# A decoder layer on eight cores: eight bias and gamma loads and the second context's load take other places in the order of SyncE's transfers

## The chip, the cores and the metric

One Trainium2 chip; the kernel runs on all 8 of its cores, each on 4 of the 32 sequences (batches), with nothing exchanged between them. The metric is device microseconds of the slowest core, the median of several executions; lower is better.

## What is computed

One pre-norm decoder layer: causal self attention with rotary positions, cross attention to a context of 361 tokens, and a soft mixture of 8 experts. Cut to what matters:

```python
q, k, v = split_heads(x @ Wq.T), split_heads(x @ Wk.T), split_heads(x @ Wv.T)   # 16 heads of 16
q, k = _rope(q, pos), _rope(k, pos)
score = jnp.einsum('bqd,bkd->bqk', q, k)                    # then causal mask, softmax / 4, @ v, @ Wo.T
...
q = (queries @ Wq + bq); k = (keys @ Wk + bk); v = (values @ Wv + bv)   # cross attention, keys = values = ctx
out = softmax(q k / 4) @ v @ Wo + bo
...
x = x + attn(layernorm(x))
x = x + xattn(layernorm(x), ctx_1024, ctx_1024, ...)        # x: 32 x 100 x 256, ctx: 32 x 361 x 256
x = x + ffn(layernorm(x), norm_gamma, slot_norm_gamma, slot_embeds, w1, b1, w2, b2)
```

## The kernel before, in words

Each engine has its own program, written by hand, and the engines meet at semaphores. The attention part is a pipeline over the core's four batches. A table gives each small stage of each engine a place within a step and a lag in steps; `stages` (called once on each engine) sorts them by place, step after step. Step 0 of the self attention handles batch 0's scores, step 1 batch 1's, and so on; the cross attention's keys and values are made beside it, and the experts follow when all batches are through.

The change is on SyncE (SP), which issues nearly all transfers, all on one hardware queue (q1). SP's program is: first a straight list of loads (`x`, the constants, the weights of the projections, the first context `ctx_dram[0]`, then biases and gammas), then its stages, in this order for step 0:

- `load_context(1)` (L492): the second context into the tile `shared` (one buffer for all batches), once the first has been rounded and split (`ctx_rounded`, `ctx_left`).
- `s_place_q(0)` (L480): four transfers that copy the rounded queries `s_q_hi` of batch 0 into a block-diagonal tile `qm_hi`, one for each row group of 32, then four for the remainders `s_q_lo` into `qm_lo`. The first waits for `s_q_rounded` (ACT, L1204), the fifth for `s_q_left` (DVE, L949).
- `place_k(0)` (L517, L520): eight transfers of the context's keys `c_k`, behind `c_k_ready` (DVE, L1021, twice); then `place_pairs` (L510), four transfers.
- then step 1: `load_context(2)`, `s_place_q(1)`, `place_k(1)`, and so on.

TensorE (PE) works in the order of its own table and never overtakes a waiting instruction. Its scores of batch b, `s_scores(b, t)` for t = 0 to 3 (L619 adds the mask, L622 multiplies `qm_hi` by the keys), wait at t = 0 for the four transfers of `qm_hi` of that batch. DVE takes row maxima of the scores (L964), the shifted scores and their exponentials follow a step later. Near the end of step 0 DVE splits the second context (L1015) and ACT rounds batch 1's queries, for which SP's step 1 waits.

The eight biases and gammas are read much later: `b_q` first by DVE's L1043, the others by PE's `bias_values`, by POOL (L1464) and in the expert part. They count on the semaphores `biases_in` and `b2_in`.

Of the kernel before, what the change touches and what calls it, by code (L numbers as in the profile page):

```python
# [15 lines left out]
B_ALL, S, D = 32, 100, 256  # L16
B = B_ALL // CORES
# [3 lines left out]
P = 128  # L21
DC = D // P
HP = P // (2 * DK)
NT = H // HP
# [13 lines left out]
def places(labels):  # L38

    names = labels.split()  # L40
    return {name: (n + 0.5) / len(names) for n, name in enumerate(names)}


def stages(parts, first, last):


    for step in range(first, last):
        turn = [(place, stage, step - offset - lag) for offset, part in parts for stage, lag, place in part]
        for _, stage, b in sorted(turn, key=lambda t: t[0]):
            if 0 <= b < B:  # L50
                stage(b)
# [51 lines left out]
def attention_and_routing(nc, x_dram, ctx_dram, w, consts, p, x, ident, snT_store, xnT_hi, xnT_lo, xn_tokens, first):  # L103


    with ExitStack() as ctx:
# [6 lines left out]
        CONTEXT = 0  # L113
# [57 lines left out]
        b_q = sb("b_q", [S, D])  # L171
        b_k = sb("b_k", [P, KG])
        b_v = sb("b_v", [P, DC])
        b_o = sb("b_o", [S, D])
        gamma = sb("gamma", [P, D])
        slot_gamma = sb("slot_gamma", [P, D])
# [19 lines left out]
        s_q_hi = sb("s_q_hi", [P, NT, S], F32R)  # L196
        s_q_lo = sb("s_q_lo", [P, NT, S], F32R)
# [60 lines left out]
        biases_in = sem("biases_in")  # L258
# [18 lines left out]
        s_q_rounded = sem("s_q_rounded")  # L277
        s_q_left = sem("s_q_left")
        s_q_hi_placed = [sem("s_q_hi_placed0"), sem("s_q_hi_placed1")]
        s_q_lo_placed = [sem("s_q_lo_placed0"), sem("s_q_lo_placed1")]  # L280
# [10 lines left out]
        s_sT_made = sem("s_sT_made")  # L291
# [103 lines left out]
        cx = places("k0 k1 v0 v1 v2")  # L395
        xa = places("pv11 mx0 max mx1 mx2 back xn mx3 mx4 st0 mx5 mx6 st1 o q st2 pv0 pv1 mx7 mx8 st3 st4 qT pv2 mx9 mx10 pv3 st5 st6 mx11 out st7 pv4 pv5 st8 pv6 pv7 mx12 st9 mx13 slots pv8 st10 mx14 st11 mx15 pv10 pv9")
# [17 lines left out]
        def before_last(stage):  # L414

            return lambda b: stage(b) if b < B - 1 else None

        def only(batch, stage, *which):

            return lambda b: stage(*which) if b == batch else None  # L420
# [19 lines left out]
        def _(sp):  # L440
# [16 lines left out]
            sp.dma_start(w_o_raw, w["so"]).then_inc(late_in, 16)  # L457
            sp.dma_start(xw_q_raw, w["q"]).then_inc(late_in, 16)
            sp.dma_start(xw_o_raw, w["o"]).then_inc(late_in, 16)
            for dst, src in ((b_q, w["b_q"]), (b_o, w["b_o"])):  # L460
                sp.dma_start(dst[:], src.partition_broadcast(S)).then_inc(biases_in, 16)
            sp.dma_start(b_v[:], w["b_v"]).then_inc(biases_in, 16)
            sp.dma_start(gamma[:], p["gamma"].partition_broadcast(P)).then_inc(biases_in, 16)
            sp.dma_start(first["gamma_col"][:], p["gamma_col"]).then_inc(biases_in, 16)
            sp.dma_start(slot_gamma[:], p["slot_gamma"].partition_broadcast(P)).then_inc(biases_in, 16)
            sp.dma_start(first["b1"][:], p["b1"]).then_inc(biases_in, 16)
            sp.dma_start(first["b2"][:, 0, :], p["b2"][0:1, :].partition_broadcast(P)).then_inc(first["b2_in"], 16)
            sp.wait_ge(filled, Q_FILLED)

            def place(rounded, left, q_hi, q_lo, hi_placed, lo_placed, b, item, hi_free, lo_free):  # L470


                for ready, free, q, qm, slots_of, placed in ((rounded, hi_free, q_hi, qm_hi, 3, hi_placed),
                                                             (left, lo_free, q_lo, qm_lo, 2, lo_placed)):
                    if free:
                        sp.wait_ge(*free)
                    sp.wait_ge(ready, b + 1)
                    for a in range(HP):
                        rows = slice(V2 * a, V2 * a + V2)
                        sp.dma_start(qm[rows, item % slots_of, :, a, :].bitcast(F32),  # L480
                                     q[rows].bitcast(F32)).then_inc(placed[b % 2], 16)

            def s_place_q(b):
                place(s_q_rounded, s_q_left, s_q_hi, s_q_lo, s_q_hi_placed, s_q_lo_placed, b, b,
                      (s_sT_made, NT * (b - 2)) if b >= 3 else None, (s_sT_made, NT * (b - 1)) if b >= 2 else None)

            def load_context(b):
                if b:

                    sp.wait_ge(ctx_left, DC * b)  # L490
                    sp.wait_ge(ctx_rounded, DC * b)
                    sp.dma_start(context, ctx_dram[b]).then_inc(context_in, 16)  # L492

            def c_place_q(b):
                if b + 1 < B:
                    sp.wait_ge(s_sT_made, NT * (b + 2))
                else:
                    sp.wait_ge(c_sT_made, UNITS * (b + 2 - B))
                sp.wait_ge(c_q_rounded, 2 * b + 2)
                for m in range(P // KH):  # L500
                    sp.dma_start(qp(b)[0:2 * KH, 2 * m:2 * m + 2, :].bitcast(F32),
                                 c_q_hi[KH * m:KH * m + KH].rearrange("p g i s -> p (g i s)").bitcast(F32).unsqueeze(1).broadcast_to([KH, 2, KG * 2 * S])).then_inc(c_q_hi_placed[b % 2], 16)
# [30 lines left out]
            def load_w1():  # L533

                sp.wait_ge(snT_made, QUADS)
                sp.dma_start(first["w1_raw"][:], p["w1"][0]).then_inc(first["w1_in"], 16)

            stages([(0, [(s_place_q, 0, sa["k"]), (load_slots, 2, sa["mx3"])]),
                    (CONTEXT, [(load_context, -1, cx["k0"] + 0.01), (before_last(place_k), 0, cx["k1"]), (only(0, place_pairs, 1), 0, cx["k1"] + 0.027), (only(0, place_pairs, 2), 0, cx["k1"] + 0.053), (only(B - 1, place_pairs, B - 1), 2, xa["max"] + 0.001), (only(B - 1, place_k, B - 1), 2, xa["max"] + 0.001)]),
                    (CROSS, [(c_place_q, -1, xa["qT"]), (only(B - 1, load_w1), 1, xa["slots"] - 0.013)])], *STEPS)  # L540

        @block.tensor
        def _(pe):
# [349 lines left out]
            route_part = [(transpose_xn, 0, rt["xn"]), (first_logits, 0, xa["back"] + 0.001), (first_transpose, 0, xa["out"] + 0.001)]  # L893

            route_part += [(only(turn, token_logits, b), 0, place) for b, ((turn, place), _) in enumerate(FILLING)]
            pe.wait_ge(early_in[0], 2 * 16)
            pe.wait_ge(cleared, 2 + NT)
# [3 lines left out]
        def _(dve):  # L901
# [247 lines left out]
            def find_max(b):  # L1149
# [20 lines left out]
                          (normalise, -1, rt["scale"] + 0.013), (first_max, 0, xa["back"] + 0.066),  # L1170
                          (invert_first_sum, 0, xa["o"] + 0.002)]
            route_part += [(only(turn, find_max, b), 0, place) for b, (_, (turn, place)) in enumerate(FILLING)]
            stages([(0, self_part), (CONTEXT, context_part), (CROSS, cross_part), (ROUTE, route_part)], *STEPS)

# [809 lines left out]
```

## Time and profile before

| | us |
|---|---|
| runs of the kernel before | 410.13, 408.94, 408.93 (median 408.94) |
| the profiled execution | 410.29 |
| span of its slowest core (core 4) | 408.5 |
| spans of all cores | 401.3 to 408.5 |

The profiled execution's own time is 1.79 us above the span of its slowest core. The profile's rows are of core 4 where nothing else is said. A row of the timeline gives start, duration, engine, line, operation, tiles and, in brackets, how long the engine had been idle before it and what ended that; "x4" means four instructions merged. The waits view adds such idle times up by who waited for whom.

### The profile page before, as it was taken

What the parts mean: (1) busy time and instruction counts of PE and PEld (TensorE: products, weight loads), DVE (VectorE), ACT (ScalarE), POOL (GpSimd) and SP (SyncE); (2) the same over time, 40 slices, a digit from 0 to 9 for tenths busy, and PEclk for the clock granted to TensorE, in tenths of its full rate; (3) what the DMA queues carried; (4) which work ended last, traced back from release to release, by engine and by line L of the source; (5) the groups of instructions that cost most, each with busy time, mean ns of one, the idle gap of its engine ahead of it and who ended that gap; (6) DMA issues with size and microseconds to landing.
All of it is one profiled execution on the core that took longest, in us unless ns stands there. A gap on an engine that the chain in (4) does not pass through costs nothing.

```text
span 408.5 us, 7309 instructions; the slowest of 8 cores (401.3 to 408.5 us)
## 1 busy us (share of the span) xinstructions
PE 371.1 (91%) x2728; PEld 320.1 (78%) x2728; DVE 273.2 (67%) x517; ACT 219.9 (54%) x410; POOL 125.0 (31%) x160
## 2 busy tenths in 40 slices
PE   2757999889898889888999999999999999999995
PEld 1656777757676667667898998998989989989894
DVE  5627576467877778487677568666785686666734
ACT  3414354564262524735946838649468285593750
POOL 8915043166231200001061250520612505206430
PEclk9968999898898989999999999999999999999999
DMA  7895637251620200203331233032321330330001
GB/s 177 184 203 85 130 87 204 42 164 51 140 63 0 62 2 2 79 26 117 103 100 33 88 108 112 1 117 103 104 40 77 112 108 9 110 105 2 0 2 40
DMA packets 16891, 33.62 MB, mean 82 GB/s; under 512 B 7568, under 2 KB 11384, under 8 KB 14680
## 3 DMA queue, kind: packets, MB, share of 16 engines
q1 hardware_dynamic: 16344, 32.33, 29.4%
q0 software_dynamic: 512, 0.82, 0.7%
q8 instruction: 22, 0.36, 0.4%
q14 instruction: 13, 0.11, 0.1%
HBM read 23.63 MB, written 0.41 MB: 59 GB/s over the span
## 4 chain that ended last, share of the span: by engine, by line
PE 52%; DVE 1%; issue 1%
PE ex_p_e L1648 22%; PE ex_p_h L1633 22%; PE ex_p_c L1664 3%; PE ex_p_l L1596 2%; PE ex_p_x L1614 2%; PE ex_p_l L1614 2%; PE ex_p_l L1604 1%; DVE ex_slots_lo L1723 0%; DVE ex_y L1759 0%; PE ex_p_c L1658 0%; DVE x_all L1766 0%; DVE ex_eo L1755 0%; DVE ex_inv L1764 0%; DVE ex_eo L1769 0%; DVE w_store L1746 0%
## 5 line engine op out<-in xcount | busy, mean ns | idle before, releaser
L1633 PE MATMUL ex_p_h<-ex_slots_hi,w_store 128*128 128x512 f32 x256 | 79.7, 392 | 0.0
L1648 PE MATMUL ex_p_e<-ex_w_hi,ex_h_hi 128*128 128x256 f32 x256 | 72.5, 283 | 0.0
L1648 PE MATMUL ex_p_e<-ex_w_hi,ex_h_lo 128*128 128x256 f32 x256 | 71.9, 281 | 0.0
L1648 PE MATMUL ex_p_e<-ex_w_lo,ex_h_hi 128*128 128x256 f32 x256 | 71.9, 281 | 0.0
L1731 DVE TENSOR_TENSOR ex_h_lo<-ex_h,ex_h_hi 128x512 fp32r<-128x512 f32 x64 | 43.3, 697 | 21.6 <-ACT ex_h_hi L1840 21.6
L1839 ACT ACTIVATE ex_h<-ex_p_h,b 128x512 f32<-128x512 f32 x64 | 44.2, 691 | 19.7 <-PE ex_p_h L1633 14.3
L1633 PEld LDWEIGHTS ex_p_h<-ex_slots_hi,w_store 128*128 128x128 f32 x256 | 47.5, 188 | 9.2
L1633 PE MATMUL ex_p_h<-ex_slots_lo,w_store 128*128 128x512 f32 x128 | 49.9, 390 | 0.0
L1648 PEld LDWEIGHTS ex_p_e<-ex_w_hi,ex_h_hi 128*128 128x128 f32 x256 | 48.3, 189 | 0.3
L1648 PEld LDWEIGHTS ex_p_e<-ex_w_hi,ex_h_lo 128*128 128x128 f32 x256 | 48.3, 189 | 0.3
L1648 PEld LDWEIGHTS ex_p_e<-ex_w_lo,ex_h_hi 128*128 128x128 f32 x256 | 48.3, 189 | 0.0
L1840 ACT ACTIVATE ex_h_hi<-ex_p_h,b 128x512 fp32r<-128x512 f32 x64 | 43.6, 682 | 0.0
L1060 DVE TENSOR_REDUCE k_rot<-p_s 100x1 f32<-100x361 f32 x64 | 31.8, 528 | 11.4 <-PE p_s L763 9.1
L1870 POOL CAST ex_combine_hi<-ex_combine 128x400 fp32r<-128x400 f32 x8 | 4.1, 517 | 113.4 <-ACT ex_combine L1824 113.4
L1292 ACT ACTIVATE eT<-p_e 120x400 f32<-120x400 f32 (+1 forms) x48 | 22.5, 502 | 27.2 <-PE p_e L781 27.0
L1879 POOL CAST ex_eo_hi<-ex_eo 128x258 fp32r<-128x258 f32 x30 | 27.7, 923 | 26.7 <-DVE ex_eo L1755 26.7
L1755 DVE TENSOR_TENSOR ex_eo<-ex_p_e,b 128x256 f32<-128x256 f32 x32 | 13.6, 425 | 30.5 <-PE ex_p_e L1648 30.5
L1633 PEld LDWEIGHTS ex_p_h<-ex_slots_lo,w_store 128*128 128x128 f32 x128 | 24.0, 188 | 5.5
L1881 POOL TENSOR_TENSOR ex_eo_lo<-ex_eo,ex_eo_hi 128x258 fp32r<-128x258 f32 x30 | 24.1, 803 | 2.4
L1746 DVE TENSOR_TENSOR w_store<-w_raw,w_store 128x2048 fp32r<-128x2048 f32 x8 | 21.6, 2702 | 0.0
L1830 ACT ACTIVATE ex_slots_hi<-ex_p_x,gamma_col 128x512 fp32r<-128x512 f32 x8 | 5.5, 687 | 26.8 <-PE ex_p_x L1614 26.8
L1839 ACT ACT_TABLE_LOAD x8 | 10.3, 1283 | 17.8 <-PE ex_p_e L1648 17.8
(287 smaller groups left out, 826.2 us busy)
## 6 DMA issues: line engine op xcount, KB each, us to landing
w_raw<-in_ffn_w_dram SPq DMA_DIRECT2D x16, 1024.0 KB, 4.8
qm_hi<-c_q_hi SPq DMA_DIRECT2D x16, 100.0 KB, 2.6
shared<-in_ctx_t_dram SPq DMA_DIRECT2D x4, 362.0 KB, 4.7
k_store<-c_k SPq DMA_DIRECT2D x8, 181.0 KB, 3.9
b<-in_ffn_b_dram SPq DMA_DIRECT2D x8, 128.0 KB, 3.4
w_raw<-in_ffn_slots_dram SPq DMA_DIRECT2D x1, 1024.0 KB, 5.2
qm_hi<-s_q_hi SPq DMA_DIRECT2D x16, 50.0 KB, 2.5
qm_lo<-s_q_lo SPq DMA_DIRECT2D x16, 50.0 KB, 2.5
```

The source lines that it names most:

```text
L1060: dve.tensor_reduce(c_nmax[:, 3 * KH + h:3 * KH + h + 1], p_s[h % 2][0:S, 0:SC], X, ALU.max, negate=True).then_inc(c_max_ready, 1)
L1292: act.activation(eT[0:nk, u % ER].rearrange("k h q -> k (h q)"), p_e[u % 2][0:nk, 0:HP * S], ACT.Exp).then_inc(c_e_ready, 1)
L1614: mm = pe.matmul(to[:, b * P:(b + 1) * P], xn_tokens[:, b, c * P:(c + 1) * P], dispatchT[:, b, :], start=True, stop=True)
L1633: mm = pe.matmul(p_h[m % 3][:, 0:R], w[:, c, cols], a[:, c, :], start=n == 0, stop=n == 3 * DC - 1)
L1648: mm = pe.matmul(p_e[b % 2][:, 0:D], a[:, m, rows], w[:, m, :], start=m == 0 and n == 0, stop=m == HC - 1 and n == 2)
L1731: dve.tensor_tensor(h_lo[:, m, :], h[:, (HC * e + m) % 3, :], h_hi[:, m, :].bitcast(F32), ALU.subtract).then_inc(h_split, 1)
L1746: dve.tensor_tensor(first["w1_lo"][:], w1_raw[:].rearrange("p a b -> p (a b)"), first["w1_hi"][:].bitcast(F32), ALU.subtract).then_inc(w1_ ...
L1755: dve.tensor_tensor(eo[:, b, 0:D], p_e[b % 2][:, 0:D], b2[:, e % 2, :], ALU.add).then_inc(e_ready, 1)
L1839: act.activation(h[:, (HC * e + m) % 3, :], p_h[m % 3][:, 0:R], ACT.Gelu, bias=b1[:, e, m:m + 1]).then_inc(h_ready, 1)
L1840: act.activation(h_hi[:, m, :], p_h[m % 3][:, 0:R], ACT.Gelu, bias=b1[:, e, m:m + 1]).then_inc(h_ready, 1)
L1879: pool.tensor_copy(eo_hi[:, b, :], eo[:, b, :]).then_inc(eo_split, 1)
L1881: pool.tensor_tensor(eo_lo[:, b, :], eo[:, b, :], eo_hi[:, b, :].bitcast(F32), ALU.subtract).then_inc(eo_split, 1)
```

## The change

The eight loads of biases and gammas leave the straight list and become a stage of their own, `load_late`, at the end of step 0 of SP's table: behind the last `place_pairs`, ahead of step 1's `load_context(2)`. The load of the second context moves from ahead of batch 0's query placement to directly behind it. No transfer is added, removed or resized, and no other engine's code is touched.

```diff
             sp.dma_start(xw_o_raw, w["o"]).then_inc(late_in, 16)
-            for dst, src in ((b_q, w["b_q"]), (b_o, w["b_o"])):
-                sp.dma_start(dst[:], src.partition_broadcast(S)).then_inc(biases_in, 16)
-            sp.dma_start(b_v[:], w["b_v"]).then_inc(biases_in, 16)
...
-            sp.dma_start(first["b2"][:, 0, :], p["b2"][0:1, :].partition_broadcast(P)).then_inc(first["b2_in"], 16)
             sp.wait_ge(filled, Q_FILLED)
...
+            def load_late():
+
+                for dst, src in ((b_q, w["b_q"]), (b_o, w["b_o"])):
+                    sp.dma_start(dst[:], src.partition_broadcast(S)).then_inc(biases_in, 16)
...
             def s_place_q(b):
                 place(s_q_rounded, s_q_left, s_q_hi, s_q_lo, s_q_hi_placed, s_q_lo_placed, b, b,
                       (s_sT_made, NT * (b - 2)) if b >= 3 else None, (s_sT_made, NT * (b - 1)) if b >= 2 else None)
...
+                if b == 0:
+                    load_context(1)
...
-                    (CONTEXT, [(load_context, -1, cx["k0"] + 0.01), ...
+                    (CONTEXT, [(lambda b: load_context(b) if b != 1 else None, -1, cx["k0"] + 0.01), ...
+                               (only(0, load_late), 0, cx["k1"] + 0.053), ...
```

SP's order before, from the last load of weights to the first placements of step 0; a name in brackets is a semaphore that the transfer waits for:

```order
L459 DMA shared<-in_w_o_dram 128x512
L461 DMA b_q<-in_w_b_q_dram 100x256
L461 DMA b_o<-in_w_b_o_dram 100x256
L462 DMA b_v<-in_w_b_v_dram 128x2
...
L466 DMA b<-in_ffn_b_dram 128x64
L467 DMA b<-in_ffn_b_dram 128x256
L492 DMA shared<-in_ctx_t_dram 128x724 [waits ctx_rounded,ctx_left,filled]
L480 DMA qm_hi<-s_q_hi 32x4x100 [waits s_q_rounded]
L480 DMA qm_hi<-s_q_hi 32x4x100 x3
```

The same place of the changed kernel:

```order
L459 DMA shared<-in_w_o_dram 128x512
L472 DMA qm_hi<-s_q_hi 32x4x100 [waits s_q_rounded,filled]
L472 DMA qm_hi<-s_q_hi 32x4x100 x3
L472 DMA qm_lo<-s_q_lo 32x4x100 [waits s_q_left]
L472 DMA qm_lo<-s_q_lo 32x4x100 x3
L491 DMA shared<-in_ctx_t_dram 128x724 [waits ctx_rounded,ctx_left]
L522 DMA route_store<-c_k 64x1x724 [waits c_k_ready]
```

Between the last weight load and batch 0's queries nine transfers are gone; the context's load now stands behind eight placements.

SP's order at the border of step 0 and step 1 in the changed kernel (before, the third row of `place_pairs` and its partner are followed by the context's load at once):

```order
L515 DMA k_store<-route_store 16x1448 [waits filled]
L515 DMA k_store<-w_store 16x1448
L478 DMA b_q<-in_w_b_q_dram 100x256
L478 DMA b_o<-in_w_b_o_dram 100x256
...
L483 DMA b<-in_ffn_b_dram 128x64
L484 DMA b<-in_ffn_b_dram 128x256
L491 DMA shared<-in_ctx_t_dram 128x724 [waits ctx_rounded,ctx_left]
L472 DMA qm_hi<-s_q_hi 32x4x100 [waits s_q_rounded]
L472 DMA qm_hi<-s_q_hi 32x4x100 x3
```

Here the eight loads now stand ahead of the third context's load and of batch 1's queries.

## Rows read from the trace of the kernel before

**Rows 1.** The page, part 1: busy us of each engine (share of the span).

```profile
PE 371.1 (91%) x2728; PEld 320.1 (78%) x2728; DVE 273.2 (67%) x517; ACT 219.9 (54%) x410; POOL 125.0 (31%) x160
```

**Rows 2.** PE's waits over the whole span: us in total, times, longest.

```profile
PE p_s L763 <- DVE k_rot L1060: 6.3, 9, 1.1
PE p_x L566 <- DMA w_raw<-in_w_qkv_dram: 5.8, 1, 5.8
PE p_s L619 <- DMA qm_hi<-s_q_hi: 4.9, 1, 4.9
```

**Rows 3.** PE's timeline: the first scores of batch 0 and of batch 1.

```profile
19.85 0.34 PE L566 MATMUL p_x<-ident,s_xn 100*128 100x100 f32 x2
25.12 0.57 PE L619 MATMUL p_s<-mask,ident 100*100 100x400 bf16 x1 [4.93 <-DMA qm_hi<-s_q_hi]
...
42.54 0.37 PE L619 MATMUL p_s<-mask,ident 100*100 100x400 bf16 x1
```

**Rows 4.** SP's timeline: DMA issues from the first bias load to step 1.

```profile
10.89 0.44 SPq L461 DMA_DIRECT2D b_q<-in_w_b_q_dram  x1
...
15.28 1.57 SPq L467 DMA_DIRECT2D b<-in_ffn_b_dram  x1
16.97 0.78 SPq L492 DMA_DIRECT2D shared<-in_ctx_t_dram  x1
17.79 3.07 SPq L480 DMA_DIRECT2D qm_hi<-s_q_hi  x4
20.91 2.54 SPq L480 DMA_DIRECT2D qm_lo<-s_q_lo  x4
23.49 1.24 SPq L517 DMA_DIRECT2D route_store<-c_k  x2
...
30.68 0.59 SPq L510 DMA_DIRECT2D k_store<-w_store  x1
36.39 0.33 SPq L492 DMA_DIRECT2D shared<-in_ctx_t_dram  x1
36.77 2.58 SPq L480 DMA_DIRECT2D qm_hi<-s_q_hi  x4
```

**Rows 5.** ACT's and DVE's timelines: when batch 0's queries and the keys are ready.

```profile
14.65 0.50 ACT L1204 ACTIVATE s_q_hi<-p_t 128x400 fp32r<-128x400 f32 x1 [0.29 <-PE p_t L592]
...
20.65 0.60 DVE L1021 SCALAR_TENSOR_TENSOR c_k<-p_e,b_k,c_k 128x362 fp32r<-128x362 f32 x1 [1.02 <-ACT c_k L1257]
```

**Rows 6.** DMA views: queries' issue to landing to 60 us; last weight load's landing.

```profile
DMA to landing us min/median/max: 2.0/3.0/5.1
...
shared<-in_w_o_dram SPq DMA_DIRECT2D x1, 256.0 KB, 7.1
```

**Rows 7.** Core 0, PE's timeline: scores of batch 0 (first, third), of batch 1.

```profile
21.95 0.37 PE L619 MATMUL p_s<-mask,ident 100*100 100x400 bf16 x1 [1.28 <-DMA qm_hi<-s_q_hi]
...
25.97 0.34 PE L619 MATMUL p_s<-mask,ident 100*100 100x400 bf16 x1
...
37.18 0.37 PE L619 MATMUL p_s<-mask,ident 100*100 100x400 bf16 x1
```

**Rows 8.** Core 5, PE's timeline: the same three places.

```profile
23.36 0.57 PE L619 MATMUL p_s<-mask,ident 100*100 100x400 bf16 x1 [2.59 <-DMA qm_hi<-s_q_hi]
...
29.74 0.33 PE L619 MATMUL p_s<-mask,ident 100*100 100x400 bf16 x1
...
40.00 0.37 PE L619 MATMUL p_s<-mask,ident 100*100 100x400 bf16 x1
```

**Rows 9.** Core 3, PE's timeline: first scores of batch 1; its span and core 4's.

```profile
43.01 0.37 PE L619 MATMUL p_s<-mask,ident 100*100 100x400 bf16 x1 [0.52 <-DMA qm_hi<-s_q_hi]
...
core 3: 406.9 us, clock 0.976
core 4: 408.5 us, clock 0.967
```

**Rows 10.** Stretches: busy us of PE, PEld, DVE, ACT, POOL, clock, DMA share, GB/s.

```profile
10.00:20.00 10.00, 7.35 (x30) 6.29 (x28) 6.31 (x14) 4.56 (x11) 9.43 (x10) 1.00 0.87 185
25.00:30.00 5.00, 4.88 (x23) 4.76 (x24) 1.82 (x5) 0.40 (x2) 0.00 (x0) 0.52 0.99 213
```

**Rows 11.** First readers: the second context (ACT) and `b_q` (DVE).

```profile
32.68 0.89 ACT L1249 CAST w_store<-shared 128x362 fp32r<-128x362 f32 x2 [2.01 <-issue]
...
77.98 0.42 DVE L1043 TENSOR_TENSOR q_rot<-p_q,b_q 100x256 f32<-100x256 f32 x1
```

More of the change, by code:

```diff
@@ L459, in _ @@
             sp.dma_start(xw_o_raw, w["o"]).then_inc(late_in, 16)
-            for dst, src in ((b_q, w["b_q"]), (b_o, w["b_o"])):
-                sp.dma_start(dst[:], src.partition_broadcast(S)).then_inc(biases_in, 16)
-            sp.dma_start(b_v[:], w["b_v"]).then_inc(biases_in, 16)
[L463 to L466, printed above, removed]
-            sp.dma_start(first["b2"][:, 0, :], p["b2"][0:1, :].partition_broadcast(P)).then_inc(first["b2_in"], 16)
             sp.wait_ge(filled, Q_FILLED)
@@ L481, in place @@
                                      q[rows].bitcast(F32)).then_inc(placed[b % 2], 16)
-            def s_place_q(b):
-                place(s_q_rounded, s_q_left, s_q_hi, s_q_lo, s_q_hi_placed, s_q_lo_placed, b, b,
-                      (s_sT_made, NT * (b - 2)) if b >= 3 else None, (s_sT_made, NT * (b - 1)) if b >= 2 else None)
+            def load_late():
+                for dst, src in ((b_q, w["b_q"]), (b_o, w["b_o"])):
+                    sp.dma_start(dst[:], src.partition_broadcast(S)).then_inc(biases_in, 16)
+                sp.dma_start(b_v[:], w["b_v"]).then_inc(biases_in, 16)
+                sp.dma_start(gamma[:], p["gamma"].partition_broadcast(P)).then_inc(biases_in, 16)
+                sp.dma_start(first["gamma_col"][:], p["gamma_col"]).then_inc(biases_in, 16)
+                sp.dma_start(slot_gamma[:], p["slot_gamma"].partition_broadcast(P)).then_inc(biases_in, 16)
+                sp.dma_start(first["b1"][:], p["b1"]).then_inc(biases_in, 16)
+                sp.dma_start(first["b2"][:, 0, :], p["b2"][0:1, :].partition_broadcast(P)).then_inc(first["b2_in"], 16)
             def load_context(b):
@@ L492, in load_context, with s_place_q @@
                     sp.dma_start(context, ctx_dram[b]).then_inc(context_in, 16)
+            def s_place_q(b):
+                place(s_q_rounded, s_q_left, s_q_hi, s_q_lo, s_q_hi_placed, s_q_lo_placed, b, b,
+                      (s_sT_made, NT * (b - 2)) if b >= 3 else None, (s_sT_made, NT * (b - 1)) if b >= 2 else None)
+                if b == 0:
+                    load_context(1)
             def c_place_q(b):
@@ L538, in _ @@
             stages([(0, [(s_place_q, 0, sa["k"]), (load_slots, 2, sa["mx3"])]),
-                    (CONTEXT, [(load_context, -1, cx["k0"] + 0.01), (before_last(place_k), 0, cx["k1"]), (only(0, place_pairs, 1), 0, cx["k1"] + 0.027), (only(0, place_pairs, 2), 0, cx["k1"] + 0.053), (only(B - 1, place_pairs, B - 1), 2, xa["max"] + 0.001), (only(B - 1, place_k, B - 1), 2, xa["max"] + 0.001)]),
+                    (CONTEXT, [(lambda b: load_context(b) if b != 1 else None, -1, cx["k0"] + 0.01), (before_last(place_k), 0, cx["k1"]), (only(0, place_pairs, 1), 0, cx["k1"] + 0.027), (only(0, place_pairs, 2), 0, cx["k1"] + 0.053), (only(0, load_late), 0, cx["k1"] + 0.053), (only(B - 1, place_pairs, B - 1), 2, xa["max"] + 0.001), (only(B - 1, place_k, B - 1), 2, xa["max"] + 0.001)]),
                     (CROSS, [(c_place_q, -1, xa["qT"]), (only(B - 1, load_w1), 1, xa["slots"] - 0.013)])], *STEPS)
```

## The prediction

> **What bounds the kernel now.** The page says that PE is busy for 91% of the span [rows 1], so a microsecond in which PE stands still is likely to reach the end unless something gives it back. The waits view comes next: one wait of PE is long and single, 4.9 us at L619 for the transfer of the queries into `qm_hi` [rows 2]. The 5.8 us at L566 are the kernel's start and are not touched; the 6.3 us at L763 are nine short ones. PE's timeline places the long wait: PE is done with its other work at 20.19 (19.85 + 0.34) and starts batch 0's scores at 25.12 [rows 3].
>
> SP's timeline shows why. The queries are rounded at 15.15 (14.65 + 0.50) [rows 5], but SP is then still issuing biases (10.89 to 16.85), then the second context, and comes to the queries at 17.79 [rows 4]. The four issues last until 20.86 and the landing is what PE waits for. Behind that PE runs to batch 1's scores, 42.54, without waiting for a transfer [rows 3], and from there to the end of the span are 408.5 - 42.54 = 365.96 us.
>
> The other cores are experiments of their own. On core 0 the same wait is 1.28 us and batch 0's scores start at 21.95 [rows 7], on core 5 it is 2.59 us [rows 8]. And core 3 shows something that core 4 hides: its scores of batch 1 wait 0.52 us for `qm_hi` [rows 9]. That second wait has hardly any slack, and the change puts eight transfers ahead of it.
>
> **Step 0: what is removed.** SP is free when the last weight load is issued, before 10.89, and waits for the rounding at 15.15. Four issues take 2.58 us where nothing hinders them [rows 4], so they end at 17.75 and the fourth begins at about 17.1. From issue to landing such a transfer takes 2.0 to 5.1 us, 3.0 in the median [rows 6]: 20.1, with 19.1 and 22.2 as ends. The last weight load, ahead of it on the queue, needs 7.1 us and is in at about 17.6 [rows 6], so it takes none of the middle value. PE can start at 20.19, so I put batch 0's scores at 20.3: 4.8 us earlier than now. What the upper end adds, 1.9 us, would only shorten the next wait, below.
>
> The second context is issued behind the eight placements, at 15.15 + 2.6 + 2.5 = 20.3 in place of 16.97. Its reader, ACT's L1249, comes 7.56 us after batch 0's scores now (32.68 against 25.12 [rows 3, 11]), hence not before 25.8 if I allow two microseconds of that for the slow clock of this stretch. The 256 KB weight load's 7.1 us [rows 6] is the worst landing shown: 27.4, 1.6 us late. I cost this at nothing, because ACT's wait runs beside a wait of PE that ends later than it (next part); if that cover were gone it would be up to 1.6 us.
>
> **Step 1: what is added.** SP's chain after the placements does not hang on PE's long wait. The keys are ready at 21.25 (20.65 + 0.60) [rows 5], so `place_k` starts there, and with `place_pairs` it takes what it takes now, 23.49 to 31.27, 7.78 us [rows 4]: 29.03. Then come the eight loads. Unhindered issues of this kind stand in the rows with 0.33 and 0.44 us; eight of them with gaps of 0.05 are 3.5 us. In their present place they take 5.96 us (10.89 to 16.85), with single ones at 1.57 us [rows 4]. The DMA engines are full in both places (0.87 and 0.99 of the time [rows 10]), but the first issues of the list, with a backlog as long, took 0.44 us; I take 3.5 and keep 5.96 as the upper end. SP is at the third context's load at 32.6, at batch 1's queries at 33.0 (0.33 + gap), begins the fourth of these at 34.9, and it lands 3.0 us later, at 37.9; the ends are 36.8 (2.0 us to land) and 42.5 (5.96 us of issues, 5.1 to land).
>
> When would PE want them? Core 0, whose first wait is short, needs 37.18 - 21.95 = 15.23 us from batch 0's scores to batch 1's [rows 7]; core 4 needs 17.42 because it runs this stretch at half clock (0.52 between 25 and 30, beside 1.00 before [rows 10]). From 20.3 that gives 35.5. PE therefore waits there from 35.5 to about 38.0, **2.5 us: half of the wait that is removed comes back one step later.** Queued behind PE's L619 are all its further instructions, and DVE's maxima behind them. SP's later steps are no issue: now it stands idle from 31.27 to 36.39 [rows 4], and the remainders and keys of batch 1 are wanted a step later.
>
> A wait of that length lowers the clock afterwards. Core 5's 2.59 us is the nearest row: from there to the third scores it needs 6.38 us, core 0 4.02 [rows 7, 8], 2.36 more; as far as batch 1's scores 16.64 against 15.23, only 1.41 more, since core 0 loses some of it later. I take 1.4, with 0 and 2.4 as ends.
>
> The Trainium skill (TensorE: Matmul & The Clock Gate, Part 1) has two clock states and prices the lower one at half of the time spent in it. By that, core 5's 6.38 us to the third scores, if all of them ran at half clock, would have cost an estimated 3.2 us rather than the 2.36 that the rows show, and the sum would be 0.8 us higher at the upper end of this term; the trace agrees on the states (0.52 and 1.00 [rows 10]), and I keep the row's price.
>
> The readers of the biases don't notice: `b_q` is read first at 77.98 [rows 11], 40 us after the new landing.
>
> **The sum,** against the profiled execution: batch 1's scores at 38.0 rather than 42.54, 1.4 for the clock, 365.96 to the end: a span of 405.4 and, with the 1.79 outside the span, 407.2 against 410.29: 3.1 us less. Core 3's remainder is shorter (406.9 - 43.01 = 363.9 [rows 9]), so core 4's kind of remainder stays the longest. The median of the runs is 1.35 below the profiled execution. If these 1.35 lie in the early wait, which differs from core to core, the change takes them away and the median after is 407.2; if they lie later it is 405.9. I say 406.5.
>
> **The rivals.** (a) The return does not happen: the eight issues run at their quickest, batch 1's queries land by 36.2 and the clock stays up. Span 36.2 + 366.0 = 402.2, execution 404.0, median about 403.3. For it: the lower end 36.8 is near; against it: the queue is full at 25 to 30 us.
>
> (b) All of it returns: the issues take 5 us and the landing 4, batch 1's scores start at 40.5, with the clock 41.9: span 407.9, median about 409: no difference. For it: the 5.96 us of now.
>
> (c) Slower: the eight loads, standing ahead of batch 1's queries on the one queue, delay them to 42.5, the upper end, and the low clock costs 2.4: 44.9 in place of 42.54, 412.6 for the execution, about 412 in the median. It decides from 43.7 on (landing and clock together). The Trainium skill (DMA: Bandwidth & Descriptors, Queues, rings and completion order) speaks for this one: each DMA engine takes the descriptors of a queue's ring in order, so the queries cannot pass the loads. The present wait on core 4, where the biases and a context stand ahead of batch 0's queries, agrees with it. What speaks against (c) are the rows: here SP has 5.1 idle microseconds that take up most of the issues.
>
> (d) The change does nothing for step 0 because the queries land no earlier than 22.2. Even then batch 1's queries, which hang on the keys' readiness, decide, and the sum stays within 0.5 us.
>
> **Chances.** The forecast (batch 1's scores plus clock loss between 38 and 41) 0.50, (a) 0.13, (b) 0.22, (c) 0.15; (d) lies within the first. About 0.3% (1.2 us) is what a measurement here can tell from no change. So faster 0.63, same 0.22, slower 0.15. The range goes from 402.6, the quick case, to 410.2, where (c) begins. The forecast's own range is 405 to 408.
>
> **What the changed profile would show.** Step 0: SP's L472 issues at 15.2, PE's first scores at 20 to 21 on all cores, no long wait there. Return: a wait of PE for `qm_hi` at batch 1's scores of 2 to 3 us on every core, near 38, spans of the cores closer together than 401 to 408, and a low clock behind it. If that wait is under 1 us, (a) is right; if batch 1's scores start behind 41, (b) or (c). The prediction is wrong if the eight issues are slower than 4.5 us, or if a core's late stretch, not its start, makes it the slowest.

## The result and the profile after

The changed kernel takes 412.06 us (median), the kernel before, timed beside it, 409.62. The ratio is 1.0063, with a 95% interval of 1.0041 to 1.0084: slower by 0.6%. Forecast were 406.5 us and a range of 402.6 to 410.2. It is rival (c) that happened. In most sets of runs below one die ran at a lower clock, so times are compared on undisturbed runs of cores 4 to 7, ratios on undisturbed runs of all cores, and one set (late_behind_slots, act_queue, split_loads, late_step1_again) by the first 90 us of its profiles alone.

The profiled execution took 412.04 us. The spans, against 401.3 to 408.5 before:

```profile
core 0: 407.6 us, clock 0.967
core 1: 407.2 us, clock 0.976
core 2: 408.2 us, clock 0.976
core 3: 410.2 us, clock 0.975
core 4: 409.6 us, clock 0.975
core 5: 405.9 us, clock 0.972
core 6: 409.0 us, clock 0.971
core 7: 407.8 us, clock 0.976
```

The cores stand closer together, as expected, but at the slow end: the mean over the eight is 408.2 (before 404.7, +3.5), the slowest 410.2 (before 408.5, +1.7). Core 3 is now the slowest. Its scores in PE's timeline, batch 0 and then batch 1 (all four of each):

```profile
20.49 0.54 PE L624 MATMUL p_s<-mask,ident 100*100 100x400 bf16 x1
...
42.53 0.57 PE L624 MATMUL p_s<-mask,ident 100*100 100x400 bf16 x1 [7.30 <-DMA qm_hi<-s_q_hi]
46.88 0.54 PE L624 MATMUL p_s<-mask,ident 100*100 100x400 bf16 x1
52.86 0.37 PE L624 MATMUL p_s<-mask,ident 100*100 100x400 bf16 x1
54.60 0.37 PE L624 MATMUL p_s<-mask,ident 100*100 100x400 bf16 x1 [0.29 <-DVE s_nmax L969]
```

The wait at batch 0 ([rows 3], and 5.20 us on core 3) is gone: 20.49. One of 7.30 us stands at batch 1 instead, where it was 0.52 [rows 9]. PE's waits, where [rows 2] had 4.9 us for the same tile:

```profile
PE p_s L624 <- DMA qm_hi<-s_q_hi: 7.3, 1, 7.3
```

SP's timeline of the same core, to be read against [rows 4]:

```profile
15.57 2.60 SPq L472 DMA_DIRECT2D qm_hi<-s_q_hi  x4
...
29.23 0.57 SPq L515 DMA_DIRECT2D k_store<-w_store  x1
29.84 0.59 SPq L478 DMA_DIRECT2D b_q<-in_w_b_q_dram  x1
30.48 1.02 SPq L478 DMA_DIRECT2D b_o<-in_w_b_o_dram  x1
...
32.94 1.44 SPq L482 DMA_DIRECT2D slot_gamma<-in_ffn_slot_gamma_dram  x1
...
34.89 0.43 SPq L484 DMA_DIRECT2D b<-in_ffn_b_dram  x1
35.42 0.37 SPq L491 DMA_DIRECT2D shared<-in_ctx_t_dram  x1
35.84 2.56 SPq L472 DMA_DIRECT2D qm_hi<-s_q_hi  x4
```

The placements end at 29.80 (forecast 29.03). The eight loads take from 29.84 to 35.32, 5.5 us, with two slow issues of 1.02 and 1.44 among them; so the queries are issued from 35.84, not 33.0. On core 4, the core of the forecast, the placements end later and the loads are quicker. Its batch 1 queries are rounded at 29.88, 6.5 us earlier than before (36.34), and then wait for SP, which is busy with placements and loads until 36.09 (SP, ACT, PE):

```profile
31.42 0.99 SPq L478 DMA_DIRECT2D b_q<-in_w_b_q_dram  x1
...
35.13 0.43 SPq L484 DMA_DIRECT2D b<-in_ffn_b_dram  x1
36.09 2.59 SPq L472 DMA_DIRECT2D qm_hi<-s_q_hi  x4
29.38 0.50 ACT L1209 ACTIVATE s_q_hi<-p_t 128x400 fp32r<-128x400 f32 x1
41.91 0.57 PE L624 MATMUL p_s<-mask,ident 100*100 100x400 bf16 x1 [6.68 <-DMA qm_hi<-s_q_hi]
```

From issue to landing (last figure) the queries of core 3 need 4.6 us where [rows 6] led to 3.0:

```profile
qm_hi<-s_q_hi SPq DMA_DIRECT2D x4, 50.0 KB, 4.6
```

The stretches of core 3 (busy time of each engine, then granted clock, DMA share, GB/s), against [rows 10]:

```profile
30.00:32.00 2.00, 1.63 (x11) 1.35 (x11) 1.91 (x6) 0.61 (x2) 1.64 (x5) 1.00 1.05 96
32.00:34.00 2.00, 1.90 (x12) 1.76 (x12) 1.15 (x3) 1.20 (x3) 1.10 (x1) 1.00 0.43 81
34.00:36.00 2.00, 1.23 (x15) 0.77 (x12) 0.96 (x2) 1.28 (x3) 0.00 (x0) 1.00 0.74 105
36.00:38.00 2.00, 0.00 (x0) 0.00 (x0) 0.00 (x0) 0.00 (x0) 0.00 (x0) 1.00 0.72 142
38.00:40.00 2.00, 0.00 (x0) 0.00 (x0) 0.00 (x0) 0.00 (x0) 0.00 (x0) 0.52 0.83 242
...
48.00:50.00 2.00, 2.00 (x8) 1.76 (x9) 1.25 (x4) 0.59 (x3) 0.00 (x0) 0.50 0.00 0
50.00:52.00 2.00, 2.00 (x8) 1.26 (x6) 0.04 (x1) 0.08 (x1) 0.00 (x0) 0.56 0.00 0
52.00:54.00 2.00, 2.00 (x22) 1.55 (x21) 1.97 (x5) 0.50 (x1) 0.00 (x0) 1.00 0.00 0
```

Two things: while the loads run the core moves 81 to 105 GB/s, and the clock falls from 1.00 to 0.50 while PE stands still and stays at half (1.2 GHz) for some 9 us of work behind the wait. From first to fourth scores of batch 1 core 3 needs 12.07 us, before 7.91 (43.01 to 50.92). From the fourth scores to the end of the span it is 355.6, before 356.0: almost nothing else changed.

### The profile page after: what moved, and what is told of

It reads as the page before. It is cut to its first block, busy times and chain, and to the rows that moved or that the text cites. A ratio compares the mean times of both kernels' runs of the same rounds, so it can differ in the third digit from the quotient of the medians.

```text
span 410.2 us, 7310 instructions; the slowest of 8 cores (405.9 to 410.2 us)
## 1 busy us (share of the span) xinstructions
PE 368.3 (90%) x2728; PEld 316.2 (77%) x2728; DVE 273.6 (67%) x517; ACT 219.9 (54%) x410; POOL 124.9 (30%) x160
## 4 chain that ended last, share of the span: by engine, by line
PE 52%; DVE 1%; issue 1%
PE ex_p_e L1653 22%; PE ex_p_h L1638 21%; PE ex_p_c L1669 3%; PE ex_p_l L1601 2%; PE ex_p_x L1619 2%; PE ex_p_l L1619 2%; PE ex_p_l L1609 1%; DVE ex_slots_lo L1728 0%; DVE ex_y L1764 0%; PE ex_p_c L1663 0%; DVE x_all L1771 0%; DVE ex_eo L1760 0%; DVE ex_inv L1769 0%; DVE ex_eo L1774 0%; DVE w_store L1751 0%
## 5 line engine op out<-in xcount | busy, mean ns | idle before, releaser
L1653 PEld LDWEIGHTS ex_p_e<-ex_w_hi,ex_h_hi 128*128 128x128 f32 x256 | 48.3, 189 | 0.3
L1653 PEld LDWEIGHTS ex_p_e<-ex_w_hi,ex_h_lo 128*128 128x128 f32 x256 | 48.3, 189 | 0.3
L1653 PEld LDWEIGHTS ex_p_e<-ex_w_lo,ex_h_hi 128*128 128x128 f32 x256 | 48.3, 189 | 0.0
L1065 DVE TENSOR_REDUCE k_rot<-p_s 100x1 f32<-100x361 f32 x64 | 31.7, 527 | 10.7 <-PE p_s L768 8.5
L969 DVE TENSOR_REDUCE s_nmax<-p_s 100x4 f32<-100x400 f32 x16 | 9.1, 571 | 17.5 <-PE p_s L627 17.5
```

Source lines behind the costliest of these rows:

```text
L1065: dve.tensor_reduce(c_nmax[:, 3 * KH + h:3 * KH + h + 1], p_s[h % 2][0:S, 0:SC], X, ALU.max, negate=True).then_inc(c_max_ready, 1)
L1653: mm = pe.matmul(p_e[b % 2][:, 0:D], a[:, m, rows], w[:, m, :], start=m == 0 and n == 0, stop=m == HC - 1 and n == 2)
```

## The experiments

The table has, from the profiles, means over the eight cores (us): start of batch 0's scores, start of batch 1's, the wait for queries there, batch 1's fourth scores, batch 3's fourth. The last two columns are from the timed runs, cores 4 to 7 against the kernel before on the same chip: the mean of the four, and the slowest of them (median). The standard error of the mean's difference is 0.2 to 0.7.

| kernel | b0 | b1 | wait | b1, 4th | b3, 4th | mean | slowest |
|---|---|---|---|---|---|---|---|
| before | 23.8 | 40.4 | 0.1 | 48.3 | 83.9 | | |
| changed (times: changed_again) | 20.4 | 41.5 | 5.7 | 52.6 | 87.7 | +4.1 | +4.3 |
| biases_only | 20.4 | 41.7 | 6.2 | 52.7 | 88.2 | +3.7 | +3.2 |
| context_only | 21.7 | 38.5 | 0.5 | 46.6 | 81.8 | -0.6 | -1.5 |
| late_step1 | 20.2 | 36.8 | 0.8 | 45.0 | 81.2 | -2.1 | -2.8 |
| rows_in_dram | 20.4 | 39.7 | 3.9 | 50.1 | 85.9 | +1.7 | +0.4 |
| small_issues | 20.9 | 40.3 | 4.1 | 50.4 | 86.0 | +2.3 | +2.3 |
| spare_wait_again | 20.7 | 42.7 | 0.8 | 50.8 | 86.3 | +3.0 | +2.1 |
| late_step2 | 20.5 | 36.5 | 0.7 | 44.4 | 83.7 | +0.9 | +1.7 |
| late_step3 | 20.5 | 36.9 | 0.8 | 45.1 | 87.7 | +4.1 | +4.3 |
| behind_slots_again | 20.4 | 37.5 | 1.3 | 46.3 | 81.5 | -2.0 | -1.5 |
| act_queue_again | 21.9 | 38.3 | 0.2 | 46.2 | 80.5 | -0.6 | -0.5 |
| split_again | 20.2 | 37.0 | 0.7 | 45.3 | 80.7 | -2.9 | -3.6 |
| split_third | 20.7 | 36.8 | 0.4 | 44.7 | 79.9 | -2.5 | -3.3 |

In most rows the lead or lag at batch 3's fourth scores is, within about 1.5 us, the difference of the mean: what happens in the first 90 us reaches the end. Act_queue_again is the exception (3.4 us of lead, 0.6 in the time); why is open. The four runs that are not in the table had medians of 424.67 (late_behind_slots), 422.95 (act_queue), 422.40 (split_loads) and 423.19 (late_step1_again) beside 426.50 before; nothing is built on these times.

**Which part costs.** The two halves of the change alone, and the loads one step later:

```diff
 biases_only
-                if b == 0:
-                    load_context(1)
...
-(lambda b: load_context(b) if b != 1 else None, -1, cx["k0"] + 0.01)
+(load_context, -1, cx["k0"] + 0.01)
 context_only
+            for dst, src in ((b_q, w["b_q"]), (b_o, w["b_o"])):
+                sp.dma_start(dst[:], src.partition_broadcast(S)).then_inc(biases_in, 16)
...
             sp.wait_ge(filled, Q_FILLED)
...
-(only(0, load_late), 0, cx["k1"] + 0.053)
 late_step1
-(only(0, load_late), 0, cx["k1"] + 0.053)
+(only(0, load_late), 1, cx["k1"] + 0.053)
```

These diffs and those below are against the changed kernel.

> Only the eight loads are moved to the end of step 0; the second context is loaded ahead of batch 0's queries as in the kernel before. Theory A: as the changed kernel, batch 0's scores at 20.5 to 22, batch 1's at 40.5 to 42.5 behind a wait of 3 to 7 us, a time of 411 to 413 (ratio 1.003 to 1.009). Theory B: without the context's move the loss is gone, 406 or less.

> Only the second context's load is moved behind batch 0's queries; biases and gammas are loaded at the start as in the kernel before. Theory A: the queries are issued about 0.8 us earlier and no longer behind 362 KB, but still behind the biases: batch 0's scores at 20.5 to 23.5 instead of 22 to 25.3, no wait above 1 us at batch 1's scores, a time of about 405 to 408 (ratio 0.99 to 0.997). Theory B (the context's move is what costs): a time above 410, with a wait behind the context on ACT.

> The changed kernel, with the eight loads at the end of step 1 of SP's transfers (behind the keys of batch 1) in place of the end of step 0. Theory A (the eight loads stand ahead of batch 1's queries, and that alone gives back the gain of step 0): batch 0's scores stay at 20 to 21 us on all cores, the wait of 3.6 to 7.3 us at batch 1's scores goes to under 1 us, they start at 35 to 36.5, the clock does not fall behind them, spans of about 400 to 403, a time of about 403 to 405, a ratio to the kernel before of about 0.985. Theory B (the loss comes from the second context's later load, or from PE's early start itself): batch 1's scores still start behind 39 and the time stays at 410 or more.

Moving the context alone changes little (0.6 us of gain, with a standard error of 0.6), moving the loads to the end of step 0 is the whole loss, and with the same eight loads a step later there is a gain of 2.1 us. In late_step1 none of the eight loads stands ahead of batch 1's queries, and PE starts their scores at 36.8 with a wait of 0.8. Theory A is right in the place and too high in the size: it had 1.5%, and 2.1 us are 0.5%. There the eight issues took 3.68 us on core 4 (41.76 to 45.44). So the cause is the place of the loads; taking them out of the start is not.

Late_step1 has a small bill of its own at batch 2 (core 4, PE's timeline):

```profile
43.65 0.37 PE L624 MATMUL p_s<-mask,ident 100*100 100x400 bf16 x1 [0.27 <-DVE s_nmax L969]
55.60 0.57 PE L624 MATMUL p_s<-mask,ident 100*100 100x400 bf16 x1 [3.60 <-DMA qm_hi<-s_q_hi]
```

> The eight loads at the end of step 1's transfers, a second time. Theory A: batch 1's scores at 35.7 to 38, and 1 to 3 us below the kernel before. Rival U: as core 4 showed, the eight issues make batch 2's queries late by 3 to 4 us on most cores, the low clock follows there, and the time is that of the kernel before within 1 us.

In the profile of this repetition the waits at batch 2 were 0.2 to 1.7 us on seven cores and none on one. Core 4's 3.6 us was not the rule, and rival U falls.

**Issues or bytes.** In rows_in_dram the rows that are spread over all partitions lie in DRAM as full tables, so that none of the five loads reads one row 100 or 128 times; small_issues has late_step1's loads and eight loads of 1 KB in their old place:

```diff
 rows_in_dram
-sp.dma_start(gamma[:], p["gamma"].partition_broadcast(P))
+sp.dma_start(gamma[:], p["gamma"])
...
 small_issues (end of step 0)
+for n in range(8):
+    sp.dma_start(spare[:, 2 * n:2 * n + 2], w["b_v"])
```

> The changed kernel, with the five repeated rows (b_q, b_o, gamma, slot_gamma, the first b2) stored as whole tables of 100 or 128 rows in memory: same places, same bytes written, but every row is read from an address of its own instead of one row 100 or 128 times. Theory C (the loads are slow because all partitions read one row of 1 KB): the eight issues take 3.5 to 4 us instead of 4.1 to 5.5, the queries behind them land in about 3 us instead of 4.6, batch 1's scores start at 37.5 to 39, a time of 407 to 410. Theory D (it is the bytes and the number of transfers, wherever they are read): batch 1's scores at 40.5 to 42.5 and 411 to 413, as the changed kernel.

> The loads at the end of step 1, and in their place at the end of step 0 eight loads of 128x2 each (1 KB) that nothing reads: the issues are there, the bytes are not. Theory M (what delays batch 1's queries is what the loads move and how slowly): the queries' issue moves by the eight issues' 3.5 us but lands in about 3 us, batch 1's scores start at 36.5 to 38 with a wait of up to 2.5 us, and the time is within 1.5 us of that of the loads at the end of step 1. Rival N (the issues themselves, or their descriptors, are the cost): the scores start at 40 to 42 as in the changed kernel, and the time is within 1.5 us of its 412.

Small_issues, core 4, SP and PE:

```profile
31.83 4.03 SPq L490 DMA_DIRECT2D spare<-in_w_b_v_dram  x8
35.95 0.38 SPq L497 DMA_DIRECT2D shared<-in_ctx_t_dram  x1
36.38 2.58 SPq L473 DMA_DIRECT2D qm_hi<-s_q_hi  x4
...
40.52 0.57 PE L630 MATMUL p_s<-mask,ident 100*100 100x400 bf16 x1 [5.61 <-DMA qm_hi<-s_q_hi]
```

Theory M falls: with almost no bytes the issues still hold SP for 4.0 us (up to 5.5 on the other cores), and batch 1's scores start at 40.3, 3.5 us behind late_step1. The changed kernel is 4.7 us behind it (41.5 against 36.8). Of theory C one half failed: with full tables the eight issues still take 3.9 to 5.4 us. What gets shorter is the time from the queries' first issue to the scores, 4.2 us in the mean where the changed kernel needs 6.0, so the scores start at 39.7. Reading distinct rows instead of one row many times thus gives 1.8 us back (between 32 and 34 core 3 moves 149 GB/s, in the changed kernel 81). Of the 4.7 us, then, about 3 are issues on SP and 1 to 2 the one-row reads, with the queries landing behind them. A load of 1 KB writes 128 rows here, the real ones 100 or 128; whether it is the issue as such or its rows that takes the time is not separated. In the time rival N holds in part: small_issues is 2.3 us above the kernel before, the changed kernel 4.1.

**The clock.** PE is kept busy ahead of its wait:

```diff
 def s_scores(b, t):
+    if t == 0 and b == 1:
+        pe.wait_ge(s_max_ready, NT); pe.wait_ge(w_left, W_Q)
+        spare_products(p_s[0], 24)
```

> The changed kernel, and ahead of TensorE's wait for batch 1's queries 24 products of weights into the scores' bank, whose result is overwritten; they change nothing else. Theory K (half of the loss is the low clock behind the wait): batch 1's scores start at the same 41 to 42.5 us, the granted clock from there to 52 us is near 1.0 instead of 0.5, the four scores of batch 1 span 8 us instead of 10.6 to 12.1, and the time is 2.7 to 4 us below the changed kernel's 412: 408 to 409.5. Rival L (the clock is no part of the loss, since the stretch is bound by something else): the scores span what they span now and the time stays at 412.

> The changed kernel itself, beside the two below on one chip. Its mean over cores in undisturbed runs was 408.4 us; the kernel before had 404.3 and 404.5 on two chips. Expected by both theories: about 4 us above the kernel before in that mean, 1 to 3 us in the time of the slowest core.

> The changed kernel with 24 products ahead of TensorE's wait for batch 1's queries. Theory K (the low clock behind the wait is a part of the loss of its own): 2 to 3.5 us below the changed kernel on the same chip, in the mean over cores. Rival L (no part of it): within 0.8 us of the changed kernel.

Core 4 of changed_again and then of spare_wait_again:

```profile
38.00:42.00 4.00, 0.00 (x0) 0.00 (x0) 0.00 (x0) 0.00 (x0) 0.00 (x0) 0.85 0.86 220
42.00:46.00 4.00, 2.59 (x15) 2.31 (x19) 0.57 (x1) 0.00 (x1) 0.00 (x0) 0.50 0.92 186
```

```profile
38.00:42.00 4.00, 4.00 (x19) 3.29 (x18) 0.00 (x0) 0.00 (x0) 0.00 (x0) 1.00 1.02 234
42.00:46.00 4.00, 4.00 (x36) 3.37 (x35) 0.80 (x2) 0.88 (x2) 0.00 (x0) 1.00 1.01 226
...
37.10 5.76 PE L557 MATMUL p_s<-xw_q_hi 128*128 128x512 f32 x24
42.70 0.33 PE L628 MATMUL p_s<-mask,ident 100*100 100x400 bf16 x1
```

The scores start no earlier (42.7 beside 42.3 in changed_again), but the four take 8.1 us in place of 10.3, and the time on the same chip is 2.2 us lower for the slowest of cores 4 to 7, in the mean over them 1.1, with a standard error of 0.5. Theory K had 2 to 3.5 in the mean: the direction is right, the size is not. The test gives the clock rather too little: on five of eight cores, core 4 among them (37.10 + 5.76 = 42.86), the scores follow directly on the products and no longer wait for the queries, so the products themselves hold the scores up. On another chip spare_in_wait stood at 1.0033 of the kernel before (1.0006 to 1.0059).

The low clock is thus a part of the loss, and how large a part stays open. In the changed kernel's profile batch 1's fourth scores come 4.3 us later than before (52.6 against 48.3). Only 1.1 of that is the later start (41.5 against 40.4); 3.2 is the slower run from the first to the fourth (11.1 against 7.9).

**Where the early gain goes.** The loads at later places:

```diff
 late_step2
-(only(0, load_late), 0, cx["k1"] + 0.053)
+(only(0, load_late), 2, cx["k1"] + 0.053)
 late_step3, in s_place_q
+                if b == B - 1:
+                    load_late()
 late_behind_slots, in load_slots
                     sp.dma_start(slots, p["slots"]).then_inc(slots_in, 16)
+                    load_late()
 split_loads
+(only(0, load_late), 1, cx["k1"] + 0.053)
...
+                if b == B - 1:
+                    load_gammas()
```

In split_loads `load_late` has `b_q`, `b_o` and `b_v`, `load_gammas` the five others, and POOL waits for four of these on a semaphore that they share with two early loads.

> The eight loads stand at the end of step 2's transfers, where SyncE idles for about 4.5 us; the rest is as in the changed kernel. Theory A (the loads ahead of batch 1's queries are the loss): batch 0's scores at 20.0 to 20.7, batch 1's at 35.7 to 38 with waits of 0 to 2 us, no wait for queries above 1.5 us at batches 2 and 3, and 3 to 6 us below the kernel before: about 404 to 406 beside 409. Rival O (an early gain of this kind does not reach the end, or comes back at a later placement): within 1 us of the kernel before.

> The eight loads stand behind batch 3's queries, the last that self attention places, about 7 us ahead of the first reader of b_q; the rest is as in the changed kernel. Theory A: as for the end of step 2, 404 to 406, and no wait of DVE for b_q. Rival P (the loads then come too late): DVE waits for b_q at 75 to 80 us and the time is 1 to 3 us above that of the loads at the end of step 2.

Both missed theory A: ratios 1.0036 (1.0005 to 1.0067) and 1.0093 (1.0066 to 1.0119), although batch 1's fourth scores come 3 to 4 us earlier than in the kernel before. The gain is lost at the next place. In late_step2 (core 0: SP, ACT, PE) the 1 MB load of the slots is issued at 62.81 (before 59.69) and needs 10.7 us to land (before 5.7), ACT waits for it, and behind ACT stand the exponentials that PE wants:

```profile
59.09 0.52 SPq L478 DMA_DIRECT2D b_q<-in_w_b_q_dram  x1
...
62.81 0.43 SPq L532 DMA_DIRECT2D w_raw<-in_ffn_slots_dram  x1
73.51 0.42 ACT L1330 ACTIVATE shared<-w_raw 128x256 f32<-128x256 f32 x1 [4.65 <-DMA w_raw<-in_ffn_slots_dram]
75.00 0.57 PE L639 MATMUL p_e<-maskT,ident 100*100 100x400 bf16 x1 [4.15 <-ACT eT L1233]
```

ACT waits for the slots on all eight cores (1.5 to 5.4 us). In late_step3 (core 4) it is `b_q`, whose reader waits for all seven loads that count on one semaphore:

```profile
77.93 0.42 DVE L1050 TENSOR_TENSOR q_rot<-p_q,b_q 100x256 f32<-100x256 f32 x1 [6.61 <-DMA b<-in_ffn_b_dram]
78.41 0.59 PE L742 MATMUL p_q<-ident,q_rot 100*128 100x100 f32 x2 [6.90 <-DVE q_rot L1050]
```

> As the loads at the end of step 2, but behind the 1 MB load of the slots instead of ahead of it. Theory S (what took the early gain away there is the slots' load, moved back by the eight issues: ScalarE waited for it with the exponentials of batch 2 queued behind): ScalarE's wait for the slots is under 1.5 us, batch 3's scores start at 71 to 74 us on the cores whose batch 2 starts at 52 to 53, and the time is 2 to 5 us below that of the loads at the end of step 2 (404.5 to 408). Rival T (batch 3's queries, now issued behind 1.6 MB, are the next to be late): TensorE waits over 2 us for them and the time is that of the loads at the end of step 2 or more.

> All eight loads behind the slots' load at the end of step 2. Theory S (ahead of it they cost the early gain because ScalarE waits for the slots): 2 to 4 us below the kernel before. Rival T (batch 3's queries are late in their place): within 1 us of it.

In the two profiles ACT waits for the slots on no core, and batch 3's fourth scores come at 81.0 and 81.5, in late_step2 at 83.7: the slots' load took that gain, as theory S had it. The time of behind_slots_again is 2.0 us below the kernel before in the mean, with an error of 0.7. One core (7) still waited 3.28 us at batch 1, with none of the eight loads ahead: its queries were issued from 31.07 on and took 8.1 us (median of the four) to land. Why they landed so late is open; such a wait can arise without the loads.

> b_q, b_o and b_v at the end of step 1's transfers, the five others behind batch 3's queries, with a semaphore of their own; the rest is as in the changed kernel. Theory A (only the loads ahead of a placement that TensorE is about to want cost anything): no wait for queries over 2 us in any batch, the slots' load where it is in the kernel before, batch 3's scores at 71 to 75, and 403 to 406. Rival U (three loads at the end of step 1 are enough to delay batch 2's queries): a wait of 2 us or more there on most cores and no gain over the kernel before.

> b_q, b_o and b_v at the end of step 1's transfers, the five others behind batch 3's queries. Theory A: 3 to 5 us below the kernel before and 6 to 9 below the changed kernel in the mean over cores. Rival U: within 1 us of the kernel before.

> b_q, b_o and b_v at the end of step 1's transfers, the five others behind batch 3's queries, once more. Theory A: 3 to 5 us below the kernel before in the time and in the mean over cores (on cores 4 to 7 of the last set it was 403.2 for the slowest beside 406.8). Rival U: within 1 us of it.

Split gains most: on two chips 2.9 and 2.5 us below the kernel before in the mean, 3.6 and 3.3 in the slowest core, and where it ran beside the changed kernel 7.9 below that in the slowest core (403.2 and 411.1, before 406.8). In split_third batch 1 waits 0.4 us and batch 3's fourth scores are at 79.9. Theory A had 3 to 5 in the mean; it is a little less, and within the errors of late_step1's 2.1.

**Another queue.** Seven of the loads on ScalarE's queue, behind the rounding of batch 0's queries; b2 goes behind the slots' load:

```diff
 def s_round_q(b): ...
+    if b == 0:
+        load_late()       # act.dma_start
```

> The changed kernel, but seven of the eight loads (not b2, which goes behind the slots' load) are issued by ScalarE on its own queue, right behind the rounding of batch 0's queries. Theory Q (SyncE's one stream of issues is what makes batch 1's queries late): SyncE is at batch 1's queries at about 31, batch 1's scores start at 35.5 to 38 us, batch 0's scores at most 1.5 us later than in the changed kernel (20 to 22), and the time is 3 to 6 us below the changed kernel's 412. Rival R (the bytes on the DMA engines are the cost, whichever queue they come by): batch 0's scores start at 22.5 to 25 as in the kernel before, or batch 1's at 40 or later, and the time is 409 to 412.

> Seven of the eight loads on ScalarE's own queue, behind the rounding of batch 0's queries. Its trace showed batch 0's scores at 21.2 to 23.7 us with waits up to 2.9, and batch 1's at 36.2 to 41.7 with waits under 1.1. Theory Q (SyncE's stream of issues is the cost, and the bytes cost little): 2 to 4 us below the kernel before. Rival R (the bytes only move the wait to batch 0's queries): within 1 us of the kernel before.

Batch 1's wait is down to 0.2 us, but batch 0's scores start at 21.9 in place of 20.4, on core 0 at 24.20 behind 3.00 us of waiting for queries that move at the same time as the loads (they land in 4.5 us there, in the changed kernel in 2.0). The seven issues also hold ScalarE itself, on core 0 from 14.92 to 18.92. Both theories are half right, and the variant gains 0.6 us (error 0.6), so nothing that is certain. The Trainium skill (DMA: Bandwidth & Descriptors, Queues, rings and completion order) has the descriptors of one ring taken in order; the runs agree so far as the loads hold up batch 1's queries on SP's own queue (5.7 us of wait) and not on ScalarE's (0.2), but SP's time for the issues goes away with them.

## Why the prediction was wrong

- **Step 0 was right.** Forecast: batch 0's scores at 20.3, on all cores alike. Measured: 20.0 to 20.7. On core 4 there is luck in it: the queries were rounded 1.4 us later than assumed (16.51), and landed in 2.0 us instead of 3.0.
- **When PE wants batch 1's queries was right:** forecast 35.5, measured on cores 3 and 4 35.23 (42.53 - 7.30, 41.91 - 6.68), on all eight 34.9 to 37.2.
- **The second context at no cost:** right on core 4, where ACT's L1254 waits 1.4 us for it (26.23) and PE's wait at batch 1 ends much later.
- **The step that failed is SP's way to batch 1's queries.** It put their scores at 38.0; measured were 41.9 on core 4 and 41.5 in the mean. The mechanism, a return of the wait one step later, was right; three terms of the sum were too small.
    - The term "eight of them with gaps of 0.05 are 3.5 us" took the unhindered issues of the head of the list. They came to 4.1 (core 4), 4.8 (core 0) and 5.5 us (core 3), 5.1 in the mean, with single issues of 0.99 (core 4) and 1.44 (core 3); the prediction had named 4.5 as the point from which it is wrong. On seven cores the upper end, 5.96, was nearer. Behind eight placements without the four pairs the same loads cost 3.7 to 4.7 (late_step1).
    - The placements ahead of them were to end at 29.03. They ended at 29.4 to 31.4, as they took 8.1 to 8.9 us rather than 7.78 and on core 4 began 1.25 us late, behind the late rounding.
    - The term "it lands 3.0 us later" became 4.1 on core 4, 4.6 on core 3. That 3.0 was the median of all landings, and these stand behind a context load and eight loads on one queue.
    - In the mean the 3.5 us that were missing are 0.9 for the placements, 1.6 for the loads and 1.0 behind the issue; on core 4 the 3.9 are 2.4, 0.7 and 0.8.
- **The clock's term, 1.4 (up to 2.4), was too small:** first to fourth scores of batch 1 take 10.59 us on core 4 and 12.07 on core 3, before 7.89 and 7.91: 2.7 and 4.2 more. In the mean over the eight it is 3.2. The row used was core 5's wait of 2.59 us; the wait became 5.7 in the mean. One core's row was also too few: on the eight cores the price is 1.8 to 4.2 and does not follow the wait's length (core 0: 3.61 us of wait, 4.0 more; core 5: 5.90 and 1.8). The Trainium skill (TensorE: Matmul & The Clock Gate, Part 1) prices the lower state at half of its time: for core 3's 42.5 to 51.8 that is an estimated 4.6 us, beside the trace's 4.2.
- **The remainder held:** core 4 needs 357.1 from the fourth scores to the end, before 358.1.

For core 4: 405.4 forecast, 3.9 for the later start, 1.3 for the clock, 1.0 less in the remainder are 409.6, its span. Rival (c), the loads ahead of batch 1's queries, had the place, the sign and nearly the time (412). It got 0.15, and what spoke against it, SP's 5.1 idle microseconds, was no slack: SP was idle until the second context was split (36.37) and batch 1's queries rounded (36.34). With step 0 early both are done by 29.92, before the loads begin at 31.42, so no idle time is left to take them up.

## What to carry to other kernels

A transfer has to be moved to a place where no placement behind it on its queue is about to be wanted: look at the next two readers behind the new place, not at the reader of the moved data alone. Late_step2 and late_step3 repeat the error at the slots and at `b_q`. Idle time of a queue is slack only as long as what it waits for doesn't come earlier by the change itself. A wait of several microseconds costs TensorE a stretch at half clock on top, here 1.8 to 4.2 us behind waits of 3.6 to 7.3; such a price is read from several cores.

## What the runs showed of the hardware

Eight loads of 1 KB each held SP for 4.0 to 5.5 us, as long as the eight with 618 KB together (4.1 to 5.5): what decides the issue is their number, or that of their rows, not their size. Between 32 and 36 us, with loads that read one 1 KB row for every partition, core 3 moved 81 and then 105 GB/s; with distinct rows it moved 149 and 156. The four copies of a batch's queries landed in 2.0 us at step 0 of the changed kernel, and in 4.1 and 4.6 behind the loads (cores 4 and 3).
